# An audio tower of convolution, linear attention and experts: queries of both batches in one bank, a third expert layer that streams tokens, second buffers, and a new order

### What does this kernel compute?

```python
def reference(x, ...):                       # x: (32, 750, 64) fp32, out: (32, 375, 64)
    h = tok(x)                               # depthwise conv, 5 taps, stride 2; norm over time and channels of a batch; PReLU
    h = h + attn(_layernorm(h))              # per batch
    return h + ffn(_layernorm(h))            # per token: 6 experts, the best 2

# attn
q, k, v = split(x @ W_qkv + b_qkv); q -= mean(q, 2); k -= mean(k, 2)
k2 = k*k / (sum(k*k, 2) + 1e-7);  k2 = k2 / max(l2 norm of k2 over the tokens, 1e-12)
q2 = q*q / (sum(q*q, 2) + 1e-7);  q2 = q2 / max(l2 norm of q2 over the channels, 1e-12)
attn = v + (q2 @ einsum('bnc,bnd->bcd', k2, v)) / sqrt(N);  return attn @ W_out + b_out

# ffn
logits = softmax(relu(f @ router_w1 + b1) @ router_w2 + b2); top 2, softmax of the two weights
h1 = relu(f @ w1[e] + b1[e]); h2 = relu(h1 @ w2[e] + b2[e]); out = h2 @ w3[e] + b3[e]   # every expert
```

### Which lines change?

The program is rewritten, with the same mathematics. The queries of both batches go into one bank, channels of batch 0 on partitions 0 to 63 and those of batch 1 on 64 to 127, by columns of the weights that are padded with zeros; so they are squared once, and the fourth powers are a tensor of their own, which a product with a column of ones for each batch sums. Keys' fourth powers are summed by a product with one column, the product of keys and values is one 128x128 matrix of both batches, of which the diagonal blocks are kept, and attention is three matmuls of 128 columns in place of six of 65. In the third expert layer the weights are stationary and the tokens stream, the batches writing partitions 0 to 63 and 64 to 127; ScalarE copies the result, three transposes turn it back, and VectorE adds it to the residual (before, GpSimd did). Most tensors that one stage hands to another have two buffers. The order of work is new on every engine, with stages 0 to 4 and stores in stage 5: bn's mean, the attention and h2 of a pair are now in one step.

```diff
-        kvn = sb("kvn", [128, 2, C + 1])
...
+        xT = sb("xT", [128, 2, TIN + 4])
+        y = sb("y", [128, 2, T])
+        stats = sb("stats", [128, 2, 6])
+        bn = sb("bn", [128, 2, 12])
+        yn = sb("yn", [128, 2, NT, TP])
+        h = sb("h", [128, 2, NT, TP])
...
+        k2 = sb("k2", [TP, 2, G, C])
+        k4 = sb("k4", [TP, 2, G, C])
+        v = sb("v", [TP, 2, NT, 2, C])
+        q2 = sb("q2", [128, 2, NT, TP])
+        q4 = sb("q4", [128, 2, NT, TP])
+        kn = sb("kn", [128, 2])
...
-            def third_layers(n, slot, B_, half):
-
-                pe.wait_ge(GA.sem, GA.at(2 * J - 1 + half, n))
-                if half == 0:
-
-                    if B_:
-                        pe.wait_ge(AT.sem, AT.at("scaled", n + 2))
-                    elif worked(n - 1):
-                        pe.wait_ge(EO.sem, EO.at("copy", n - 1))
-                for g in range(half * NT, (half + 1) * NT):
-                    dst = bt[0:TP, g * C:(g + 1) * C]
-                    nc.tensor.matmul(dst, gateT[:, slot, g, :], b3_parts[:, :],
-                                     start=True, stop=False)
-                    for j in range(J):
-                        i = nc.tensor.matmul(dst, e2g[:, j, g, :], w3[:, j, :],
-                                             start=False, stop=j == J - 1)
-                i.then_inc(EO.sem, 1)
...
+                if on4:
+                    pe.wait_ge(GATED_21.sem, GATED_21.at(p4))
+                    for b in range(2):
+                        nc.tensor.matmul(bt[b * C:(b + 1) * C, 0:T], b3_parts[:, :],
+                                         gateT[:, slot, b * NT:(b + 1) * NT, :], start=True, stop=False)
+                    for j in range(J):
+                        for b in range(2):
+                            i = nc.tensor.matmul(bt[b * C:(b + 1) * C, 0:T], w3[:, j, :],
+                                                 e2g[:, slot, j, b * NT:(b + 1) * NT, :], start=False, stop=j == J - 1)
+                    i.then_inc(THIRD_PRODUCT.sem, 1)
...
+                    for b in range(2):
+                        col, rhs = Q0 - b * C, l1[:, 1 - slot, b * NT:(b + 1) * NT, :]
+                        nc.tensor.matmul(bx[:, 0:T], stack_hi[:, col:col + P], rhs, start=b == 0, stop=False)
+                        i = nc.tensor.matmul(bx[:, 0:T], stack_lo[:, col:col + P], rhs, start=False, stop=b == 1)
+                    i.then_inc(QUERIES.sem, 1)
...
+                    pe.wait_ge(THIRD_COPIED.sem, THIRD_COPIED.at(p4))
+                    for j in range(NT):
+                        i = nc.tensor.transpose(bt[0:TP, j * 128:(j + 1) * 128], e_out[:, slot, j, :], ident)
+                    i.then_inc(OUT_TURNED.sem, 1)
...
+                    pe.wait_ge(Q_FOURTH.sem, Q_FOURTH.at(p1))
+                    if worked(p1 - 1):
+                        pe.wait_ge(SHIFTED.sem, SHIFTED.at(p1 - 1))
+                    for j in range(NT):
+                        i = nc.tensor.matmul(bs[0:TP, AT0 + 2 * j:AT0 + 2 * j + 2], q4[:, 1 - slot, j, :], batches[:, :],
+                                             start=True, stop=True, skip_group_check=True)
+                    i.then_inc(Q_NORM.sem, 1)
...
+                        i = nc.tensor.matmul(bs[:, 0:128],
+                                             k2[:, 1 - slot, 2 * j:2 * j + 2, :].rearrange("p b c -> p (b c)"),
+                                             v[:, 1 - slot, j, :, :].rearrange("p b c -> p (b c)"),
+                                             start=j == 0, stop=j == NT - 1, skip_group_check=True)
+                    i.then_inc(KV_PRODUCT.sem, 1)
...
-                    pe.wait_ge(QC.sem, QC.at("q4", b))
-                    pe.wait_ge(KN.sem, KN.at("kvn1", b))
-
-                    if worked(n - 1):
-                        pe.wait_ge(EO.sem, EO.at("copy", n - 1))
-                    elif worked(b - 1):
-                        pe.wait_ge(AT.sem, AT.at("scaled", b - 1))
-                    for g in range(G):
-                        i = nc.tensor.matmul(bt[0:TP, g * (C + 1):(g + 1) * (C + 1)], q2[:, g, :],
-                                             kvn[:, g // NT, :], start=True, stop=True)
-                    i.then_inc(AT.sem, 1)
...
+                        i = nc.tensor.matmul(bt[0:TP, j * 128:(j + 1) * 128], q2[:, 1 - slot, j, :], kvn[:, 1 - slot, :],
+                                             start=True, stop=True, skip_group_check=True)
...
-                    V.tensor_tensor(
-                        t1[:, :, :].rearrange("p (b j) c -> p b j c", b=2),
-                        hc[:, :, :, :].rearrange("p j b c -> p b j c"),
-                        ln1[:, 2, :].rearrange("p (b j) -> p b j", b=2).unsqueeze(3)
-                        .to_broadcast([TP, 2, NT, C]), ALU.mult).then_inc(L1.sem, 1)
...
+                    dve.wait_ge(MOVED1.sem, MOVED1.at(p1))
+                    V.tensor_tensor(t1[:, 1 - slot, :, :], hc[:, 1 - slot, :].rearrange("p (g c) -> p g c", g=G),
+                                    per_token(ln1[:, 1 - slot, 2, :]), ALU.mult).then_inc(SCALED1.sem, 1)
...
+                    dve.wait_ge(OUT_TURNED.sem, OUT_TURNED.at(p4))
+                    dve.wait_ge(RESIDUAL_COPIED.sem, RESIDUAL_COPIED.at(p4))
+                    V.tensor_tensor(y_out[:, slot, :, :, :],
+                                    bt[0:TP, 0:384].rearrange("p (j b c) -> p b j c", j=NT, b=2),
+                                    y_out[:, slot, :, :, :], ALU.add).then_inc(RESIDUAL_ADDED.sem, 1)
...
-            for s in range(first):
+                run(s, s % 2, [s == 0] + [0 <= s - stage < PAIRS for stage in range(5 + 1)])
+
+            for s in range(6):
                 peeled(s)
-            with eng.Fori(first // 2, PAIRS // 2) as half:
+            with eng.Fori(6 // 2, PAIRS // 2) as half:
                 for parity in range(2):
-                    run(2 * half + parity, parity, [False] + [True] * 5)
```

More of the change, by code:

```diff
@@ L31, in at, with __init__ @@
         return len(self.steps) * pair + self.steps[step]
[L34 to L42, removed]
+class Done:
+    def __init__(self, sem):
+        self.sem = sem
+    def at(self, pair):
+        return pair + 1
 def audio_tower(nc, x, w, const, out, E, H, RH, TAPS):
@@ L198, in audio_tower @@
[L198 to L213, removed]
@@ new lines, in audio_tower @@
+        X_COPIED0 = Done(sem("x_copied0"))
+        X_TURNED1 = Done(sem("x_turned1"))
+        X_COPIED1 = Done(sem("x_copied1"))
+        TAP0 = Done(sem("tap0"))
+        TAP1 = Done(sem("tap1"))
+        TAP2 = Done(sem("tap2"))
+        TAP3 = Done(sem("tap3"))
+        TAP4 = Done(sem("tap4"))
+        BN_STATS = Done(sem("bn_stats"))
+        BN_AGGR = Done(sem("bn_aggr"))
+        BN_MEAN = Done(sem("bn_mean"))
+        BN_DEV = Done(sem("bn_dev"))
+        BN_VAR_C = Done(sem("bn_var_c"))
@@ new lines, in audio_tower @@
+        BN_VAR = Done(sem("bn_var"))
+        BN_VAR_EPS = Done(sem("bn_var_eps"))
+        BN_RSTD = Done(sem("bn_rstd"))
+        BN_SCALE = Done(sem("bn_scale"))
+        BN_SHIFT0 = Done(sem("bn_shift0"))
+        BN_SHIFT = Done(sem("bn_shift"))
+        NORMED = Done(sem("normed"))
+        PRELU = Done(sem("prelu"))
+        CENTRED1 = Done(sem("centred1"))
+        SQUARED1 = Done(sem("squared1"))
+        MOVED1 = Done(sem("moved1"))
+        SUM1 = Done(sem("sum1"))
+        VAR1 = Done(sem("var1"))
@@ new lines, in audio_tower @@
+        Q_CLAMPED = Done(sem("q_clamped"))
+        Q_RLEN = Done(sem("q_rlen"))
+        ATT_SCALED = Done(sem("att_scaled"))
+        PLUS_VALUES = Done(sem("plus_values"))
+        H2 = Done(sem("h2"))
+        STATS2 = Done(sem("stats2"))
+        DM2 = Done(sem("dm2"))
+        DM_SQUARED2 = Done(sem("dm_squared2"))
+        VAR2 = Done(sem("var2"))
+        MEAN2 = Done(sem("mean2"))
+        VAR_EPS2 = Done(sem("var_eps2"))
+        RSTD2 = Done(sem("rstd2"))
+        CENTRED2 = Done(sem("centred2"))
@@ new lines, in audio_tower @@
+        MARKED1 = Done(sem("marked1"))
+        FIRST1 = Done(sem("first1"))
+        ONE1 = Done(sem("one1"))
+        REST = Done(sem("rest"))
+        SECOND = Done(sem("second"))
+        EXP_SECOND = Done(sem("exp_second"))
+        MARKED2 = Done(sem("marked2"))
+        FIRST2 = Done(sem("first2"))
+        ONE2 = Done(sem("one2"))
+        GAP = Done(sem("gap"))
+        EXP_GAP = Done(sem("exp_gap"))
+        EXP_GAP_1 = Done(sem("exp_gap_1"))
+        WEIGHT1 = Done(sem("weight1"))
+        PART = Done(sem("part"))
@@ L233, in peeled @@
             def peeled(s):
-                run(s, s % 2, [s == 0] + [0 <= s - stage < PAIRS for stage in range(5)])
-            first = 6
-            for s in range(first):
+                run(s, s % 2, [s == 0] + [0 <= s - stage < PAIRS for stage in range(5 + 1)])
+            for s in range(6):
                 peeled(s)
-            with eng.Fori(first // 2, PAIRS // 2) as half:
+            with eng.Fori(6 // 2, PAIRS // 2) as half:
```

(124 more changed lines are left out.)

1487 lines of the change are left out of this document (651 added, 836 removed).

### What did one profiled run look like?

The page is one execution under the profiler, slowest core; times in us unless marked ns, Lnnn a source line. Parts: engine busy times, 40 slices in busy tenths (PEclk is TensorE's granted clock), DMA queues, the critical chain, the costliest instruction groups (busy, mean ns, idle before and its releaser), DMA issues.

```text
span 397.7 us, 9437 instructions
## 1 busy us (share of the span) xinstructions
PE 345.9 (87%) x2678; PEld 275.0 (69%) x2678; DVE 294.9 (74%) x1163; ACT 272.5 (69%) x570; POOL 160.7 (40%) x165
## 2 busy tenths in 40 slices
PE   0437787799999999999999999999999999899894
PEld 0226576567878686968686878788787878687564
DVE  5445375788787888889797988888988887658540
ACT  1355545787887778787878787868787885845650
POOL 0040426162717172635354453627171818162210
PEclk9999999999999999999999999999999999999998
DMA  4211001000110101020202020201010000000000
GB/s 113 59 37 41 22 19 33 8 1 2 28 33 27 35 18 44 8 50 0 58 0 58 0 58 0 58 0 49 9 42 16 19 0 21 1 21 2 19 20 22
DMA packets 29581, 10.44 MB, mean 26 GB/s; under 512 B 24958, under 2 KB 29430, under 8 KB 29558
## 3 DMA queue, kind: packets, MB, share of 16 engines
q1 hardware_dynamic: 29044, 10.03, 10.1%
q10 hardware_dynamic: 514, 0.13, 0.2%
HBM read 7.09 MB, written 3.07 MB: 26 GB/s over the span
## 4 chain that ended last, share of the span: by engine, by line
issue 31%; PE 31%; POOL 19%; DVE 8%; ACT 6%; DMA 2%; POOLq 1%; SPq 0%; DVEq 0%; ACTq 0%
PE bt L500 7%; PE bh L404 5%; POOL at L312 3%; POOL ln L353 3%; POOL ln L346 3%; PE bt L551 3%; POOL hl L304 2%; POOL hl L308 2%; POOL bn L329 2%; DMA x_in<-x_dram 2%; PE bx L666 2%; PE bx L427 2%; PE bh L382 2%; PE bl L374 2%; POOL kn L339 2%
## 5 line engine op out<-in xcount | busy, mean ns | idle before, releaser
L698 ACT ACTIVATE e<-bh,cols 128x375 f32<-128x375 f32 x192 | 101.1, 571 | 3.4 <-PE bh L404 1.8
L404 PE MATMUL bh<-e,w 128*128 128x375 f32 x192 | 76.9, 496 | 0.9
L500 PE MATMUL bt<-w,e2g 128*125 128x64 f32 x576 | 72.6, 277 | 0.0
L500 PEld LDWEIGHTS bt<-w,e2g 128*125 128x125 f32 x576 | 69.1, 189 | 0.6
L937 DVE TENSOR_TENSOR e2g<-e,bk 128x375 f32<-128x375 f32 x96 | 51.9, 542 | 5.5 <-ACT e L698 2.8
L925 DVE SCALAR_TENSOR_TENSOR y<-xT,cols,y 128x375 f32<-128x375 f32 x64 | 38.9, 608 | 4.7 <-ACT y L786 3.0
L329 POOL TENSOR_TENSOR bn<-bn,minus_half 128x1 f32<-128x1 f32 x16 | 9.0, 560 | 81.0 <-DVE bn L1146 81.0
L339 POOL TENSOR_TENSOR kn<-kn,minus_half 64x2 f32<-64x2 f32 x16 | 11.2, 698 | 69.1 <-DVE kn L1248 69.1
L382 PE MATMUL bh<-l,stack_hi 128*128 128x375 f16 x96 | 31.0, 324 | 9.2 <-ACT e L698 9.1
L404 PEld LDWEIGHTS bh<-e,w 128*128 128x128 f32 x192 | 31.1, 190 | 9.1 <-ACT e L698 4.5
L427 PE MATMUL bx<-const_in,x_in 125*128 125x125 f32 x96 | 18.9, 312 | 17.8 <-DMA x_in<-x_dram 9.6
(11 more groups left out here) (163 smaller groups left out, 871.7 us busy)
## 6 DMA issues: line engine op xcount, KB each, us to landing
x_in<-x_dram SPq DMA_DIRECT2D x32, 187.5 KB
out_dram<-y_out SPq DMA_DIRECT2D x32, 93.8 KB
stack<-stack_dram SPq DMA_DIRECT2D x1, 320.0 KB
const_in<-squares_const SPq DMA_DIRECT2D x1, 192.0 KB, 2.2
w<-w_dram SPq DMA_DIRECT2D x1, 192.0 KB
w<-w_dram ACTq DMA_DIRECT2D x1, 96.0 KB
head<-head_dram SPq DMA_DIRECT2D x1, 48.2 KB
pick_in<-pick_const SPq DMA_DIRECT2D x1, 36.0 KB
```

What stands on the lines that cost most here:

```text
L404: nc.tensor.matmul(bh[i % 2][:, 0:T], w2[:, j, :], e1[:, j, b * NT:(b + 1) * NT, :], start=True, stop=True).then_inc(E2P.sem, 1)
L500: i = nc.tensor.matmul(dst, e2g[:, j, g, :], w3[:, j, :], start=False, stop=j == J - 1)
L698: nc.scalar.activation(dst[:, j, b * NT:(b + 1) * NT, :], bh[i % 2][:, 0:T].rearrange("p (j t) -> p j t", j=NT), ACT.Relu, bias=bias[:, j: ...
```

### How long did it take before?

| | |
|---|---|
| median of 3 runs | 400.15 us (398.9 to 400.66) |
| profiled execution | 399.62 us, span 397.7 us |
| TensorE busy | 345.9 us (87% of the span) |
| TensorE weight loads | 275.0 us (69%) |
| VectorE busy | 294.9 us (74%) |
| ScalarE busy | 272.5 us (69%) |
| GpSimd busy | 160.7 us (40%) |
| granted TensorE clock | 0.997 |

### What was expected?

TensorE was taken to bound the kernel before, and the one-bank chain to limit the gain: 19.4 us a pair, fifteen times 1.0 us off, less 1 us for weights at the start, gave 386 us (368 to 404 in 8 of 10).

### What happened to the run time?

Slower: a run takes 1.4% more time than it did.

The kernel became slower: 405.88 us median (404.75 to 406.44) against 400.4 us for the kernel before (four runs), ratio 1.014 with a 95% interval of 1.0105 to 1.0175. The profiled execution took 405.91 us, its span 404.0 us.

The account below looks back on a forecast made before the run.

Parts of the forecast that it names:

- weights queued ahead of the input x: At the kernel's start: weight loads queued before x cost 1 us, taken off the 15 us gain.
- TensorE bounds the kernel: Steady part of the kernel before, 200 to 221 us: TensorE is the limit, busy 20.25 of 21.00 us.
- The saving in the third layer: Third expert layer on TensorE: 4.3 us a pair becomes about 2.4, 1.9 saved, if both batches' halves run side by side.
- the chain through attention: Each pair, centring matmul through keys and attention to residual: 16 us of work, 3 us until the next centring.
- 19.4 us a pair: New kernel's steady part: time taken for a pair, within an estimate of 19 to 20 us whatever TensorE saves.
- 20.4 us a pair for the kernel before: Steady part of the kernel before: a pair costs some 20.4 us, sixteen times; filling and draining is the rest.
- the one bank, bx: Each pair's chain from centring to residual goes through bank bx, and the next pair's centring waits for it.
- The strongest way to a slower kernel that the prediction named: Halves not side by side, one-bank chain meets other work in in-order queues: 21 us a pair, near 409 us; slower 0.18.

### Why was the prediction wrong?

Forecast was 386 us (368 to 404), faster; measured were 405.88 us, 1.4% slower.

**The main cause of the loss is the start.** The prediction charged 1 us for weights queued ahead of the input x. The rewrite queues all ten weight loads ahead of the first pair's input, and the second pair's input behind a wait for the last part of the weights' setup. The first centring matmul starts at 28.05 us in place of 22.61. With these loads in the old order and nothing else changed, the kernel took 400.31 us, ratio 1.0013 (0.9987 to 1.0038) to the kernel before: they cost 5.6 us, and this term was mis-sized by 4.6. The first input transposes alone moved from 9.62 to 12.63 us, and the second input, issued only at 25.3 us, I had not looked at; with the loads put back the first interval between centrings fell from 26.83 to 24.49 us.

**The first step that failed: TensorE was not the limit.** The prediction read "busy 20.25 of 21 us" as "TensorE bounds the kernel". With the third layer's weight products left out of the kernel before, some 3.9 us a pair off TensorE, the period fell from 20.89 to 20.62 us and the time by 6 us. A list that is nearly full while something else holds it looks just like a bound. The saving in the third layer was right: its records run side by side, 1.99 us for twelve. The Trainium skill, "TensorEngine Tiling (Array Packing)", Key Properties, says that different tiles can execute weight loads and matmuls in parallel. The trace agrees, with 1.99 us where one after another they would take 3.8. But it saved time that nobody waited for: leaving those matmuls out altogether brought the kernel after from 21.10 to 21.00 us a pair.

**The main cause why there was no gain, and the step with the largest error: the chain through attention was sized too short.** A pair takes 21.10 us in the new kernel, against 20.89 before. The prediction added up one pair's chain, from the centring matmul through keys and attention to the residual h2, to 16 us, put 3 us from there to the next centring, and took 19.4 us a pair. In the trace they are 17.6 us (227.08 to 244.65) and 3.5 us (223.55 to 227.08), so 21.1: 1.7 us a pair too little, about 25 us over fifteen. Its 20.4 us a pair for the kernel before was too low as well: that is the mean over all intervals, short first ones included, and in the steady part they are 20.89. That a chain through attention holds the new period, to within 0.1 us, is shown: 1.0 us more of GpSimd work between attention and h2 costs 0.86 us a pair and 13.5 us in all; in the kernel before, where attention had a step of its own, the same add cost nothing (400.21 us). What closes the chain was named wrongly. It was said to be the one bank, bx, but h2 had read that bank 3.5 us before the next centring. That matmul waits for VectorE's PReLU, which stands behind h2 in VectorE's list (with the third layer's products left out it shows as a wait of 1.40 us); a second bank was not tried. Nor is it a single file of operations. A power of 1.33 us that lies on the chain, cut to 0.20, gave back 0.14 us a pair, as lists of other pairs' work run beside it at nearly the same length.

**The strongest way to a slower kernel that the prediction named had nearly the right number for partly the wrong reason.** It wanted the two halves not to run side by side, and a pair to take 21 us, ending near 409 us. The halves did run side by side, and a pair took 21.10 us all the same.

**What was not in the sum at all** is that the longer step makes the fill longer and the drain shorter. The first four intervals took 17.1 us more, 2.4 of them by the late second input, and what follows the last centring 18.5 us less. This is luck for the forecast: against it the first centring came 4.4 us late and the fifteen intervals took 325.6 us where 19.4 each make 291, 34.6 more (25 of it the 1.7 us a pair, the rest the long first four). The drain, 18.5 us shorter, brings these 39.0 us down to the 20 us that the forecast missed by. In the fill TensorE also ran at the lower of its two levels: a centring's six records take 1.64 us at 28 and 55 us and 0.82 at 227 us, after long waits. That was so in the kernel before too (1.64 us in its first three), so it does not explain the difference.

Left open: what sets the 20.89 us of the kernel before. Neither leaving 3.9 us of TensorE's work out, nor making the first norm's power cheap, nor doing GpSimd's add twice moved it by more than 0.3 us; its VectorE is busy 18 of 21 us and holds the PReLU that TensorE waits for once its own work is out, but no run took work off VectorE there. Open too is whether some order of the new kernel reaches less than 21.1 us. The one that I tried, with the first norm's power ahead of the second norm's low part on GpSimd, took 451.66 us.

### What carries over to other kernels?

An engine that is busy 96% of a steady stretch isn't shown to be the bound; leave a piece of its work out and time that, before a rewrite is built to relieve it. When stages of a software pipeline are merged into one step, add up one item's dependent chain in that step first. Where the engines' lists put the next item's first link behind its end, as VectorE's list does here with the PReLU behind h2, the period can't be shorter, however little each engine has to do. And in a rewrite look at the first 30 us by themselves: two loads in the wrong place cost here 5.6 us, the whole of the loss.

### What did the runs show of the hardware?

- Two fp32 matmuls of 375 columns that use different 64-column halves of the array overlap nearly fully: twelve records in 1.99 us, where twelve over the whole array, at the 0.32 us each takes in the kernel before, would take 3.8 (an estimate).
- TensorE ran at the lower of its two levels early on, with long waits between its work: in the first 60 us of the kernel after, 375-column fp16 matmuls start 0.31 to 0.32 us apart, later 0.16. The granted clock in the windows of the first 60 us read 1.00 all the same, so there the starts tell more than the column. The Trainium skill, "TensorE: Matmul & The Clock Gate", section "Wait — 56ns, not 53.3ns?", gives N / 1.2 GHz from start to start for a cold array and N / 2.4 GHz plus about 2.5 ns for a warm one. The trace agrees with both (an estimate by that rule for 375 columns: 312 and 159 ns).
- GpSimd's power of 125x6 elements takes 1.33 us, a product of the same shape 0.20.
- VectorE's PReLU of 128x375 elements took a median of 0.60 us in the kernel after, but 1.56 us in the first pair, beside a GpSimd operation of 1.88 us; that the one slowed the other was not tested.
